# A fused decoder layer: the maxima transfers move ahead of the stack reads in the DMA queue, and the bounce buffer gets another layout

**Trace summary.** The page is one execution under the profiler, slowest core; times in us unless marked ns, Lnnn a source line. Parts: engine busy times, 40 slices in busy tenths (PEclk is TensorE's granted clock), DMA queues, the critical chain, the costliest instruction groups (busy, mean ns, idle before and its releaser), DMA issues. The chain is left out here.

```text
span 1371.7 us, 32449 instructions
## 1 busy us (share of the span) xinstructions
PE 1167.9 (85%) x11271; PEld 987.9 (72%) x11271; DVE 993.3 (72%) x1764; ACT 842.3 (61%) x1660; POOL 619.4 (45%) x865
## 2 busy tenths in 40 slices
PE   4498998889989899899987227999999999999965
PEld 3376776767766666666654126999999999999933
DVE  1356776867768788888874396888888888788636
ACT  2144454444546565565554026999999999899735
POOL 3003535445353444535435353555555554454348
PEclk9679999999999999999988557999999999999978
DMA  5886877868778787787730038677677777677265
GB/s 121 169 155 133 162 143 147 161 141 170 151 157 165 167 160 161 160 163 165 136 78 17 18 123 278 226 231 227 228 233 238 241 237 238 209 231 228 88 201 183
DMA packets 170372, 234.50 MB, mean 171 GB/s; under 512 B 20640, under 2 KB 130720, under 8 KB 170272
## 3 DMA queue, kind: packets, MB, share of 16 engines
q1 hardware_dynamic: 159136, 204.29, 60.6%
q0 software_dynamic: 10048, 28.85, 6.4%
q10 hardware_dynamic: 1088, 0.00, 0.0%
HBM read 175.98 MB, written 56.39 MB: 169 GB/s over the span
## 5 line engine op out<-in xcount | busy, mean ns | idle before, releaser
L442 ACT ACTIVATE probs<-t_bank 128x768 f32<-128x768 f32 (+1 forms) x256 | 235.1, 918 | 322.5 <-PE t_bank L723 190.6
L1410 DVE TENSOR_TENSOR wl<-w_raw,wh 128x512 fp32r<-128x512 f32 x312 | 215.2, 691 | 23.7 <-ACT wh L1376 2.7
L542 DVE TENSOR_REDUCE maxima<-s_bank 128x6 f32<-128x768 f32 x128 | 122.1, 954 | 113.1 <-PE s_bank L696 112.0
L1376 ACT ACTIVATE wh<-w_raw 128x512 fp32r<-128x512 f32 x312 | 198.9, 639 | 6.6 <-PEq L971 6.6
L538 DVE TENSOR_REDUCE maxima<-s_bank 128x4 f32<-128x1024 f32 x128 | 156.3, 1221 | 57.1 <-PE s_bank L686 55.5
L387 POOL TENSOR_TENSOR ot_lo<-ot,ot_hi 128x256 fp32r<-128x256 f32 x64 | 45.5, 732 | 330.3 <-ACT ot_hi L493 330.3
L1452 PE MATMUL h_bank<-xh,wh 128*128 128x256 f32 x624 | 180.6, 289 | 1.5 <-DVE xl L1414 1.5
L1452 PE MATMUL h_bank<-xl,wh 128*128 128x256 f32 x624 | 177.3, 284 | 0.0
L1452 PE MATMUL h_bank<-xh,wl 128*128 128x256 f32 x624 | 176.8, 283 | 0.0
L1404 DVE TENSOR_TENSOR hl<-h,hh 128x256 fp32r<-128x256 f32 x312 | 132.9, 426 | 60.4 <-ACT h L1366 55.2
L1434 PE MATMUL y_bank<-wh,hl 128*128 128x256 f32 x624 | 175.9, 282 | 0.0
(11 more groups left out here) (269 smaller groups left out, 2898.3 us busy)
## 6 DMA issues: line engine op xcount, KB each, us to landing
w_raw<-in_L_xattn_e_w_dram SPq DMA_DIRECT2D x78, 1024.0 KB, 5.4
q_stack<-qk_bounce SPq DMA_DIRECT2D x64, 256.0 KB, 4.5
k_stack<-qk_bounce SPq DMA_DIRECT2D x64, 256.0 KB, 7.2
qk_bounce<-q_hi SPq DMA_DIRECT2D x32, 256.0 KB
qk_bounce<-q_lo SPq DMA_DIRECT2D x32, 256.0 KB
qk_bounce<-k_hi SPq DMA_DIRECT2D x32, 256.0 KB
qk_bounce<-k_lo SPq DMA_DIRECT2D x32, 256.0 KB
q_stack<-qk_bounce SPq DMA_DIRECT2D x64, 128.0 KB, 5.0
```

The costliest lines, as they stand in the source:

```text
L442: a.activation(probs[g % 2][:, 2 * (p % 2):2 * (p % 2) + 2].rearrange("p h a s -> p h (a s)")[:, :, 0:cols], t_bank[:, :].rearrange("p (h ...
L542: v.tensor_reduce(maxima3[s][:, :, half, :, i].rearrange("p q c -> p c q"), s_bank[:, :].rearrange("p (c n) -> p c n", c=2)[:, :, 0:3 * P] ...
L1376: a.activation(piece(wh[near.parity], j), piece(w_raw[near.parity], j), ACT.Copy).then_inc(act_w, 1)
L1410: v.tensor_tensor(piece(wl[near.parity], j), piece(w_raw[near.parity], j), piece(wh[near.parity], j).bitcast(F32), ALU.subtract).then_inc( ...
```

**Starting point.**

| | before |
|---|---|
| time, median of 3 (lowest to highest) | 1375.23 us (1370.65 to 1376.49) |
| profiled execution: time, span | 1373.69 us, 1371.7 us |
| TensorE busy | 1167.9 us (85%) |
| VectorE busy | 993.3 us (72%) |
| ScalarE busy | 842.3 us (61%) |
| GpSimd busy | 619.4 us (45%) |
| DMA queue of the sync engine (q1) | 159136 packets, 204.29 MB, 60.6% of 16 engines' span |

**Task.**

```python
B, S, D, H, FF, E, K = 16, 256, 256, 16, 1024, 8, 2      # fp32 throughout
def attn(q_in, kv_in, wq, bq, wk, bk, wv, bv, wo, bo, causal):
    Q, Kp, V = (q_in @ wq + bq), (kv_in @ wk + bk), (kv_in @ wv + bv)   # split into H heads of 16
    scores = einsum('bqhd,bkhd->bhqk', Q, Kp) / sqrt(16)
    if causal: scores = where(tril, scores, -inf)
    return einsum('bhqk,bkhd->bqhd', softmax(scores), V).reshape(B, S, D) @ wo + bo
x = layernorm(x + attn(x, x, ..., causal=True), ln1)
x = layernorm(x + attn(x, ctx, ..., causal=False), ln2)
x = layernorm(x + moe(x), ln3)     # softmax(x @ rw + rb), top 2 of 8 experts, gelu(x w1 + b1) w2 + b2
```

**Modification.** In the queue, the maxima of the current item's second half still come first in a cycle, but the stack reads, until now the last thing in the cycle before, stand behind them. Those maxima are turned on TensorE and negated on ScalarE in slot 0 instead of slot 1, and each half is placed by one transfer instead of two. The bounce is laid out so that each half's heads lie together: it is written by eight transfers in runs of 1 KB (before: four, in runs of 2 KB), and stacks are read in runs of 8 KB instead of 1 KB. To free bank and slots, the router logits go from slot 1 to slot 4 into another PSUM bank and are copied out by ScalarE instead of VectorE, the key and value projections each begin a slot or less earlier, the copy of V moves from slot 5 to slot 4, and the router bias is added once behind the attention stage.

```diff
@@ -238,25 +237,24 @@
             def place_maxima(it, half):
 
                 eng.wait_ge(act_m, 2 * it + half + 1)
-                for c in range(2):
-                    at = TILE * c + ROWS
-                    eng.dma_start(q_stack[it % NSTK][at:at + 1, 4 * half:4 * half + 4, :].bitcast(F32),
-                                  m_neg[half][it % 2][4 * c:4 * c + 4, :].bitcast(F32)).then_inc(m_placed[half][it % 2], 16)
+                eng.dma_start(q_stack[it % NSTK][ROWS:P:TILE, 4 * half:4 * half + 4, :].bitcast(F32),
+                              m_neg[half][it % 2][:, :].bitcast(F32)).then_inc(m_placed[half][it % 2], 16)
 
             def write_bounce(it, n, q, ready):
 
                 eng.wait_ge(ready, done(it))
                 for part, parts in enumerate((proj_hi, proj_lo)):
-                    eng.dma_start(bounce[it % 2, n, part].rearrange("d (g t) -> g d t", g=HC),
-                                  parts[q][:, :, :].rearrange("p c t -> p (c t)").bitcast(F32)).then_inc(bounced[it % 2], 16)
+                    for i in range(DC):
+                        eng.dma_start(bounce[it % 2, n, part].rearrange("d (c g t) -> c g d t", c=DC, g=HC)[i],
+                                      parts[q][:, i, :].bitcast(F32)).then_inc(bounced[it % 2], 16)
 
             def read_stack(it, n, dst, pieces):
 
                 for c in range(2):
                     for at, part, m in pieces:
                         at += TILE * c
-                        eng.dma_start(dst[it % NSTK][at:at + m * HD, :, :].bitcast(F32),
-                                      bounce[it % 2, n, part:part + m].rearrange("a d (g c t) -> c (a d) g t", g=HC, c=DC)[c]
+                        eng.dma_start(dst[it % NSTK][at:at + m * HD, :, :].rearrange("p g t -> p (g t)").bitcast(F32),
+                                      bounce[it % 2, n, part:part + m].rearrange("a d (c x) -> c (a d) x", c=DC)[c]
                                       ).then_inc(stacked[it % NSTK], 16)
 
             load_x(0)
@@ -270,11 +268,17 @@
...
+                load, proj, stacks, smax, now = c + 5, c + 3, c + 2, c + 1, c
                 if there(now):
                     place_maxima(now, 1)
+                if there(stacks):
+                    eng.wait_ge(bounced[stacks % 2], 128 * (stacks // 2 + 1))
+
+                    wait(eng, pe_t, NPAIR * (stacks - NSTK + 1))
+                    read_stack(stacks, 0, q_stack, ((0, 0, 2), (2 * HD, 0, 1)))
+                    read_stack(stacks, 1, k_stack, ((0, 0, 1), (HD, 0, 2)))
                 if there(load) and load > 0:
                     load_x(load)
                 if there(load) and is_cross(load):
@@ -305,12 +309,6 @@
                     write_bounce(proj, 1, "k", dve_k)
                 if there(smax):
                     place_maxima(smax, 0)
-                if there(proj):
-                    eng.wait_ge(bounced[proj % 2], 64 * (proj // 2 + 1))
-
-                    wait(eng, pe_t, NPAIR * (proj - NSTK + 1))
-                    read_stack(proj, 0, q_stack, ((0, 0, 2), (2 * HD, 0, 1)))
-                    read_stack(proj, 1, k_stack, ((0, 0, 1), (HD, 0, 2)))
             for k in range(2):
                 eng.wait_ge(stored[k], ITEMS // 2 * 16)
 
@@ -445,7 +443,7 @@
             def minus_max(it, half):
 
                 eng.wait_ge(pe_mt, 2 * it + half + 1)
-                wait(eng, m_placed[half][it % 2], 32 * (it // 2))
+                wait(eng, m_placed[half][it % 2], 16 * (it // 2))
                 bk = misc[0] if half else misc[2]
...
@@ -455,7 +453,7 @@
...
                 if q == "q" and it > 0:
-                    eng.wait_ge(bounced[(it - 1) % 2], 64 * ((it - 1) // 2 + 1))
+                    eng.wait_ge(bounced[(it - 1) % 2], 128 * ((it - 1) // 2 + 1))
                 bias = qk_bias[("c" if is_cross(it) else "s") + q]
@@ -482,8 +480,8 @@
                             eng.wait_ge(pe_x2t, done_cross(norm - 1))
                             wait(eng, pe_lg, done_cross(norm - 2))
                             a.activation(x2t[:, :, :].rearrange("p c t -> p (c t)"), misc[1][:, :], ACT.Copy).then_inc(act_x2t, 1)
-                    if p == 1 and there(now):
-                        minus_max(now, 1)
+                        if there(now):
+                            minus_max(now, 1)
                     if p == 2:
                         if there(proj):
                             high_part(proj, "q", 2, pe_q, act_q)
@@ -493,15 +491,20 @@
                             a.activation(ot_hi[:, :, :], ot[:, :, :], ACT.Copy).then_inc(act_ot, 1)
                     if p == 3 and there(proj):
                         high_part(proj, "k", 1, pe_k, act_k)
+                    if p == 4 and there(proj):
+                        eng.wait_ge(v_ones, NSTK)
+                        eng.wait_ge(pe_v, done(proj))
+                        wait(eng, pe_av, G * (proj - NSTK + 1))
+                        a.activation(v_aug[proj % NSTK][:, :, :, 0:HD].rearrange("p t h d -> p (t h) d"),
+                                     misc[0][:, :].rearrange("p (k d) -> p k d", d=HD), ACT.Copy).then_inc(act_v, 1)
                     if p == 5:
                         if there(smax):
                             minus_max(smax, 0)
-                        if there(proj):
-                            eng.wait_ge(v_ones, NSTK)
-                            eng.wait_ge(pe_v, done(proj))
-                            wait(eng, pe_av, G * (proj - NSTK + 1))
-                            a.activation(v_aug[proj % NSTK][:, :, :, 0:HD].rearrange("p t h d -> p (t h) d"),
-                                         misc[0][:, :].rearrange("p (k d) -> p k d", d=HD), ACT.Copy).then_inc(act_v, 1)
+                        if there(norm - 1) and is_cross(norm - 1):
+                            it = norm - 1 - B
+                            eng.wait_ge(pe_lg, it + 1)
+                            a.activation(tables.lg[:, it * ST:(it + 1) * ST, :].rearrange("p t e -> p (t e)"),
+                                         misc[2][:, S:S + ST * E], ACT.Copy).then_inc(act_lg, 1)
                     if p == 6 and there(turn):
                         eng.wait_ge(pe_xt, done(turn))
                         wait(eng, pe_v, done(proj))
@@ -608,14 +611,6 @@
                     if p == 1 and there(fin):
                         divide(fin, 1)
                         turn_heads(fin)
-                    if p == 2 and there(norm - 1) and is_cross(norm - 1):
-                        it = norm - 1 - B
-                        eng.wait_ge(pe_lg, it + 1)
-
-                        wait(eng, act_m, 2 * done(now))
-                        v.tensor_tensor(tables.lg[:, it * ST:(it + 1) * ST, :],
-                                        misc[0][:, S:S + ST * E].rearrange("p (t e) -> p t e", e=E),
-                                        rb_row[:, :].unsqueeze(1).to_broadcast([P, ST, E]), ALU.add).then_inc(dve_lg, 1)
                     if p == 2 and there(norm):
                         k = norm % 2
                         eng.wait_ge(dve_y, done(norm))
@@ -703,7 +698,7 @@
                 if it < NSTK and p == 0:
                     eng.wait_ge(ones_placed, 16 * 2 * NSTK)
                 if p % 4 == 0:
-                    eng.wait_ge(m_placed[p // 4][it % 2], 32 * (it // 2 + 1))
+                    eng.wait_ge(m_placed[p // 4][it % 2], 16 * (it // 2 + 1))
                 wait(eng, act_exp, NPAIR * it + p)
                 rows = [slice(TILE * c, TILE * c + ROWS + 1) for c in range(2)]
...
@@ -808,6 +803,11 @@
                             last.then_inc(pe_bv, 1)
                         if there(fin):
                             values(fin, G - 1)
+                        if there(now):
+
+                            wait(eng, dve_ct, done_cross(proj))
+                            wait(eng, act_v, done(proj - 1))
+                            max_rows(now, 1)
                         if there(proj):
                             if proj in (0, B):
                                 eng.wait_ge(w_split, 1 if proj == 0 else 8)
@@ -816,50 +816,44 @@
                             wait(eng, dve_y, done(fin - 1))
                             wait(eng, act_m, 2 * done(now) - 1)
                             project(proj, "q", 2, 0, pe_q)
-                    if p == 1:
-
+                    if p == 1 and there(proj):
+                        project(proj, "q", 2, 1, pe_q)
+                        if proj in (0, B):
+                            eng.wait_ge(w_split, 2 if proj == 0 else 8)
                         wait(eng, dve_ct, done_cross(proj))
+
+                        wait(eng, act_x2t, done_cross(norm - 1))
+                        project(proj, "k", 1, 0, pe_k)
+                    if p == 2 and there(proj):
+                        project(proj, "k", 1, 1, pe_k)
+                        if proj == 0:
+                            eng.wait_ge(w_split, 3)
+
+                        wait(eng, act_m, 2 * done(now))
```

(59 more changed lines are left out.)

**After the run.** Run time went up by 0.91%.

The changed kernel takes 1385.88 us (median of six, 1382.87 to 1389.87) against 1374.34 us before in the same comparison (1369.29 to 1378.41): ratio 1.0091, 95% interval 1.0061 to 1.0121. It is slower by 0.9%, a small loss that is clear of the noise, where 2.7% less was forecast.

The account below looks back on a forecast made before the run. The prediction took TensorE to be the limit in the attention stage, with gaps waiting on the maxima's transfer. Minus 46.4, plus about 7, plus 2 gave about 37 us gained: 1338 us, range 1324 to 1360.

Parts of the forecast that it names:

- The wait that should go: Attention stage, slot 4: TensorE's wait for the second half's maxima behind the stack reads, expected to go in every cycle.
- the whole 46.4 us: TensorE gaps ending on the maxima's transfer: 33.9 us before the causal weights and 12.5 us before the cross weights.
- plus about 7 for waits that remain or reappear: Attention stage: about 7 us given back for waits that remain or reappear on VectorE and ScalarE.
- minus 46.4 for the waits on the maxima: Attention stage: TensorE's waits on the negated maxima's transfer into the query stack, 46.4 us taken off.
- plus 2 for the moved work: Router logits moved, an extra ScalarE copy and one addition behind the stage: 1 to 3 us, entered as 2.
- then have almost a whole cycle: DMA queue: stack reads issued behind the second half's maxima have almost a whole cycle; no separate size given.
- shorter reads were to pay for finer writes: Bounce layout: reads in 8 KB runs take less queue time, which pays for the finer 1 KB writes.
- The rival that I priced: Slot 0: finer bounce writes delay first-half maxima 2 us or more per cycle; 64 us against 46, about 1393 us; slower 0.06.

**Why the prediction was wrong.**

**The main cause.** The change makes the kernel 11.5 us slower because it puts the stack reads behind maxima that slot 0 has to make first, in a queue where the next slot 0's own maxima must then wait for those reads, the loads and the writes. With the reads alone put back to the end of the cycle and all else of the change kept, the kernel took 1345.85 us; with them moved it takes 1385.88 us: the place of the reads costs 40.0 us. What else the change does gains: the new layout put alone into the kernel before took it from 1375.94 us to 1353.14 us, 22.8 us less. The moved work with one transfer for each half goes from there to 1345.85 us, but these 7.3 us are not clear of the noise: the two kernels' runs overlap (1345.64 to 1359.24 us, 1339.54 to 1349.82 us). So about 30 us gained and 40 lost. The 40.0 us are not all waiting for maxima: between the profiled executions of these two kernels (reads moved, reads put back), over the 27 cycles behind the first, the time differs by 41.8 us, the waits for maxima by 28.2 us, and TensorE's busy time by 10.0 us (519.2 against 509.2), at a granted clock of 0.94 to 0.96 against 0.97.

**What limits the kernel.** That TensorE was the limit and that its large gaps ended on the maxima's transfer, 46.4 us in all, was right. With the maxima sent through ScalarE's queue, which also lets the reads start earlier, these waits fell to 4.8 us and the time to 1326.15 us, 49.8 us below the kernel before.

**The wait that should go.** It did go: the wait of slot 4 for the second half's maxima was 38.9 us and is 0. The forecast took off the whole 46.4 us for it; the other 7.5 us were slot 0's, 6.8 of them in the very first cycle.

**The step that failed** is the term "plus about 7 for waits that remain or reappear", in the sum of minus 46.4 for the waits on the maxima, plus 7, plus 2 for the moved work. The wait of slot 0 for the first half's maxima had been 7.5 us and became 57.6 us, 50 us more. The forecast said that the reads "then have almost a whole cycle". They have, as far as their data is concerned, which is needed only a cycle later. But the queue also carries a small transfer that is urgent, issued at the end of the same cycle, and everything issued before it is its lead time. Before, the two halves of the maxima shared the queue's load between them: one stood behind the reads (1.5 MB), the other behind the loads and writes. After, one stands behind nothing and the other behind all, about 3 MB. The trace of one cross cycle has it as a ring: slot 0 starts at 501.69, its maxima leave at 504.18, reads from 504.82, the engines are busy without a gap until about 523, and the next slot 0 starts at 523.30. The cycle's length of 21.6 us is the 3.1 us from slot 0 to the first read and 18.5 us in which the DMA engines are never idle; before, those first microseconds of the cycle were queue work too, the reads being issued from 499.00, before slot 0 at 500.50. With the reads alone put back, 1345.85 us lies within the range that was forecast (1324 to 1360). The layout, which the sum put at nothing (shorter reads were to pay for finer writes), gained 22.8 us by itself, and so hid part of the loss.

**The rival that I priced.** About 1393 us, because slot 0 waits 2 us or more longer in each cycle: the symptom was nearly right (50.1 us more over 32 cycles is 1.6 us in each), the reason given, the fine bounce writes, was not. With the new layout and its fine writes alone in the kernel before, slot 0 waited 11.3 us against 7.5. With the coarse writes and the short reads of before back in the changed kernel, the time went up to 1416.24 us and the waits to 67.7 us. No run has the fine writes without the long reads. The layout shortens the queue's work, so it helps whichever wait is bound by the queue: 22.8 us in the old order, 30.4 us in the new.

**Within the profile**, the first cycle of the weights starts 2.2 us earlier (67.47 against 69.67), the 27 cycles after it take 586.72 against 579.86 us, 6.9 us more, and the next four 89.3 against 80.75 us, 8.5 us more; together 13.2 us, of 13.0 us between the spans. The 27 cycles have 15.3 us more waiting for maxima (51.2 against 35.9) but grow by less, since TensorE is busy for 8.2 us less in them (519.2 against 527.4 us); what saves this was not separated. The last four are not a matter of these waits, which fell there from 3.7 us to 0: TensorE is busy for 80.2 us in them against 70.0, at a lower granted clock. Two of the four, with the busy us (and count) of TensorE's matmuls, its weight loads, VectorE, ScalarE and GpSimd, then the granted clock, the DMA share and GB/s. Before:

```profile
691.20:712.20 21.00, 16.16 (x162) 9.85 (x158) 14.34 (x22) 9.83 (x12) 8.24 (x11) 0.84 0.50 89
712.20:730.30 18.10, 15.53 (x162) 9.78 (x158) 14.33 (x22) 9.84 (x12) 8.25 (x11) 0.91 0.05 17
```

After:

```profile
696.50:718.50 22.00, 18.40 (x160) 12.21 (x156) 14.29 (x20) 9.86 (x13) 8.19 (x11) 0.76 0.47 85
718.50:743.50 25.00, 21.60 (x162) 13.71 (x158) 14.36 (x20) 9.86 (x13) 8.19 (x11) 0.62 0.03 12
```

The kernel with the reads put back has the same slow end (25.0 us at 0.62) and is still 30.1 us faster than the kernel before, so the end does not explain what the place of the reads costs. But it is a good part of the small net loss. It is also longer in every kernel that has the moved work: the stretch of the last four takes 86.2 to 92.0 us in the four of them, against 80.8 us before and 82.1 us with the new layout alone. What lowers the clock there stays open: it was not tested.

**What to carry to other kernels.**

Where one queue carries both bulk transfers and a small transfer that an engine waits for, price a reordering for every small transfer in the queue: sum what stands ahead of each in one period, and draw the ring of slot, transfer and next slot. A bulk transfer whose data has time to spare can still be what an urgent one waits for, and a bulk transfer made to wait for something that the busy engine has yet to produce leaves the DMA engines idle at the start of the period and late at its end. Better than either order measured here was a queue of its own for the urgent transfer, which also kept it from holding the bulk up: 59.7 us below the changed kernel and 19.7 us below the better order, with the same bytes.

**What the runs showed of the hardware.**

- A small transfer issued by ScalarE is not held up as one in the sync engine's queue is. In one causal cycle of the changed kernel the first half's maxima are negated by 230.63, issued by the sync engine at 232.40, behind the eight writes, and slot 0, which waits 2.4 us for them, starts at 237.50, 5.1 us after the issue. Issued by ScalarE at 229.36, right behind the negation and while the writes are still being issued (226.13 to 231.40), they are there before 233.72, within 4.4 us, and slot 0 waits for nothing. So part of the gain is the earlier issue. That they also overtake queued writes fits, but is not shown: the profile gives no landing time for them, and in this kernel the reads start earlier too. The Trainium skill, DMA: Bandwidth & Descriptors, section Queues, rings and completion order, says that each DMA engine takes turns between the queue rows it has work for, a packet at a time, and that the sync engine and ScalarE have a row each. The fall of the waits from 57.6 to 4.8 us agrees with it, though no view shows the packets.
- The same 204.3 MB in 133152 packets take 55.8% of the 16 engines' span of 1384.7 us where 159136 packets took 60.6% of 1371.7 us: runs of 8 KB for reads more than pay for runs of 1 KB in place of 2 KB for writes. The issues got shorter too: four reads in 1.78 us against 2.54 us.
- With the waits gone the causal cycles settle: in the kernel with the maxima in ScalarE's queue TensorE is busy for 216.53 of 219 us at a granted clock of 1.00.

```profile
107.00:326.00 219.00, 216.53 (x2968) 173.49 (x2960) 181.80 (x329) 122.82 (x212) 120.61 (x167) 1.00 0.80 179
```
